# Output projection of a graph attention kernel: eight buffers, x behind the stores, weights and three tiles loaded earlier

## The diff under test

`project` gets eight buffers each for heads, reciprocals, x and y. x has a semaphore of its own, which only the add waits for, and a buffer's x is issued after the store of that buffer's y. The weight matrix and the heads of tiles 0, 1 and 2 are loaded by SyncE at the end of the last part of the attention, into `nat` buffers that are free there, ahead of the stores of the last pair of batches. `attend` gets the `early` record passed through; the wait for the copied weight matrix on TensorE stays ahead of the first tile.

```diff
+RINGS = 8
+EARLY_PAIRS = (3 * P * P) // (2 * N) + 1
...
+        early = Early(wo, nat[1][:, 0:H * P],
+                      [nat[0][:, 0:VC * P], nat[0][:, VC * P:2 * VC * P], nat[1][:, H * P:(H + VC) * P]],
+                      sem("wo_loaded"), [sem(f"heads_loaded{b}") for b in range(RINGS)])
...
             if part + 1 < PARTS:
                 load_adjacency(sp, part + 1, range(2))
+            else:
+                sp.wait_ge(turned, PARTS * RT * NG + START)
+                sp.dma_start(early.wo_raw, early.wo[:, :]).then_inc(early.wo_loaded, 16)
+                for b in range(2):
+                    sp.wait_ge(out_stored[b], 16 * CH * (HALF * (PARTS - 1) + EARLY_PAIRS) + START)
+                for n, buffer in enumerate(early.heads):
+                    sp.dma_start(buffer.rearrange("p (h g) -> p h g", g=P),
+                                 o_d.rearrange("h (r g) -> r h g", g=P)[n * P:(n + 1) * P]
+                                 ).then_inc(early.heads_loaded[n], 16)
             for b in range(2):
                 store(HALF - 1, b)
...
-            sp.dma_start(wo_raw, wo[:, :]).then_inc(wo_loaded, 16)
-            def load(quad, b, rows=P):
-                i = quad * 4 + b
+            def load_heads(n, b):
+                i = n * RINGS + b
                 sp.wait_ge(turned, i + 1)
+                sp.dma_start(heads[b], o_rows[bass.ds(i * P, P), :, :]).then_inc(loaded[b], 16)
+            def load_x(n, b, rows=P):
+                i = n * RINGS + b
                 sp.wait_ge(added, i + 1)
-                sp.dma_start(heads[b], o_rows[bass.ds(i * P, P), :, :]).then_inc(loaded[b], 16)
-                sp.dma_start(x_in[b][0:rows, :], x[bass.ds(i * P, rows), :]).then_inc(loaded[b], 16)
+                sp.dma_start(x_in[b][0:rows, :], x[bass.ds(i * P, rows), :]).then_inc(x_loaded[b], 16)
...
-            for b in range(4):
-                load(0, b)
-            with sp.Fori(1, QUADS) as quad:
-                for b in range(4):
-                    load(quad, b)
-                    store(quad - 1, b)
+            for b in range(len(ready.heads), RINGS):
+                load_heads(0, b)
+            for b in range(RINGS):
+                load_x(0, b)
+            with sp.Fori(1, ROUNDS) as n:
+                for b in range(RINGS):
+                    load_heads(n, b)
+                    store(n - 1, b)
+                    load_x(n, b)
...
-                dve.wait_ge(loaded[b], (quad + 1) * 32)
+                dve.wait_ge(loaded[b], (n + 1) * 16)
...
+                dve.wait_ge(x_loaded[b], (n + 1) * 16)
-                dve.wait_ge(y_stored[b], quad * 16 + START)
+                dve.wait_ge(y_stored[b], n * 16 + START)
```

More of the change, by code:

```diff
@@ L1 @@
 from contextlib import ExitStack
+from dataclasses import dataclass
 import concourse.bass as bass
@@ L97, in build @@
                 banks, flatp, acc)
-        attend(nc, sem, adj, qk_d, shift_d, v_d, o_d, bias, nat + nat_more, keys, queries, values, xd, xg, attended, ident,
+        early = Early(wo, nat[1][:, 0:H * P],
+                      [nat[0][:, 0:VC * P], nat[0][:, VC * P:2 * VC * P], nat[1][:, H * P:(H + VC) * P]],
+                      sem("wo_loaded"), [sem(f"heads_loaded{b}") for b in range(RINGS)])
+        attend(nc, sem, early, adj, qk_d, shift_d, v_d, o_d, bias, nat + nat_more, keys, queries, values, xd, xg, attended, ident,
                small, flag, scores, banks, flatp, acc)
         used[0] = 0
-        project(nc, sem, carve, x, wo, o_d, out, ident, banks, flatp, acc)
+        project(nc, sem, carve, x, out, o_d, early, ident, banks, flatp, acc)
 def prepare(nc, sem, carve, x, wq, wk, wv, qk_d, qnorm_d, v_d, o_d, shift_d, nat, keys, ident, small, flag,
@@ L412, in _ @@
             nc.vector.tensor_tensor(piece_c, shift_rest[:, :], piece_b, ALU.subtract).then_inc(shift_piece, 1)
+@dataclass
+class Early:
+    wo: object
+    wo_raw: object
+    heads: list
+    wo_loaded: object
+    heads_loaded: list
 class Path:
@@ L481, in before, with attend @@
         return self.kind[:t].count(kind)
-def attend(nc, sem, adj, qk_d, shift_d, v_d, o_d, bias, nat, keys, queries, values, xd, xg, attended, ident, small,
+def attend(nc, sem, early, adj, qk_d, shift_d, v_d, o_d, bias, nat, keys, queries, values, xd, xg, attended, ident, small,
            flag, scores, banks, flatp, acc):
     fast, general = Path("fast", True), Path("general", False)
-    args = (adj, qk_d, shift_d, v_d, o_d, bias, nat, keys, queries, values, xd, xg, attended, ident, small, scores,
+    args = (early, adj, qk_d, shift_d, v_d, o_d, bias, nat, keys, queries, values, xd, xg, attended, ident, small, scores,
             banks, flatp, acc)
@@ L527, in _, with attention_programs @@
             either(dve, "vector")
-def attention_programs(nc, sem, path, adj, qk_d, shift_d, v_d, o_d, bias, nat, keys, queries, values, xd, xg,
+def attention_programs(nc, sem, path, early, adj, qk_d, shift_d, v_d, o_d, bias, nat, keys, queries, values, xd, xg,
                        attended, ident, small, scores, banks, flatp, acc):
@@ L933, in value_band, with project @@
     return flat.rearrange("(y c) -> y c", c=VROW)[:, 0:NT * VC]
-def project(nc, sem, carve, x, wo, o_d, out, ident, banks, flatp, acc):
-    wo_raw = carve(H * P)
+def project(nc, sem, carve, x, out, o_d, ready, ident, banks, flatp, acc):
+    wo_raw, heads = ready.wo_raw, [buffer.rearrange("p (h g) -> p h g", g=P) for buffer in ready.heads]
+    heads += [carve(VC * P).rearrange("p (h g) -> p h g", g=P) for _ in range(RINGS - len(heads))]
+    wo_loaded, loaded = ready.wo_loaded, ready.heads_loaded
     wo_t = carve(H * P).rearrange("p (h o) -> p h o", o=P)
-    heads = [carve(VC * P).rearrange("p (h g) -> p h g", g=P) for _ in range(4)]
     heads_t = [carve(H * P).rearrange("p (h r) -> p h r", r=P) for _ in range(2)]
-    recip = [carve(P) for _ in range(4)]
-    x_in = [carve(P) for _ in range(4)]
-    y = [carve(P) for _ in range(4)]
+    recip = [carve(P) for _ in range(RINGS)]
+    x_in = [carve(P) for _ in range(RINGS)]
+    y = [carve(P) for _ in range(RINGS)]
     o_rows = o_d.rearrange("h (r g) -> r h g", g=P)
-    wo_loaded, wo_turned, wo_ready = sem("wo_loaded"), sem("wo_turned"), sem("wo_ready")
-    loaded = [sem(f"heads_loaded{b}") for b in range(4)]
+    wo_turned, wo_ready = sem("wo_turned"), sem("wo_ready")
+    x_loaded = [sem(f"x_loaded_again{b}") for b in range(RINGS)]
     inverted, divided, turned, copied = sem("inverted"), sem("divided"), sem("heads_turned"), sem("heads_copied")
     summed, added = sem("summed"), sem("added")
-    y_stored = [sem(f"y_stored{b}") for b in range(4)]
-    FOUR, TWO = 4, 2
-    QUADS = NT // 4
+    y_stored = [sem(f"y_stored{b}") for b in range(RINGS)]
+    TWO = 2
+    ROUNDS = NT // RINGS
     rows_of = lambda i: P if i < NT - 1 else LAST
@@ L958, in all_tiles @@
         def all_tiles(engine, tile):
-            with engine.Fori(0, QUADS) as quad:
-                for b in range(4):
-                    tile(quad, b)
-            for b in range(NT - 4 * QUADS):
-                tile(QUADS, b)
+            with engine.Fori(0, ROUNDS) as turn_no:
+                for b in range(RINGS):
+                    tile(turn_no, b)
+            for b in range(NT - RINGS * ROUNDS):
+                tile(ROUNDS, b)
         @block.sync
         def _(sp):
-            for s, credit in ((turned, FOUR), (added, FOUR), (copied, TWO), (summed, TWO)):
+            for s, credit in ((turned, RINGS), (added, RINGS), (copied, TWO), (summed, TWO)):
                 sp.sem_inc(s, credit)
@@ L982, in store @@
-            def store(quad, b, rows=P):
-                i = quad * 4 + b
-                sp.wait_ge(added, i + 1 + FOUR)
-                sp.dma_start(out[bass.ds(i * P, rows), :], y[b][0:rows, :]).then_inc(y_stored[b], 16)
-            for b in range(4):
-                load(0, b)
-            with sp.Fori(1, QUADS) as quad:
-                for b in range(4):
-                    load(quad, b)
-                    store(quad - 1, b)
-            for i in range(4 * QUADS, NT + 4):
-                if i < NT:
-                    load(i // 4, i % 4, rows_of(i))
-                store(i // 4 - 1, i % 4, rows_of(i - 4))
@@ L997, in _, with store @@
-            for b in range(4):
-                sp.wait_ge(y_stored[b], 16 * len(range(b, NT, 4)) + START)
+                sp.dma_start(x_in[b][0:rows, :], x[bass.ds(i * P, rows), :]).then_inc(x_loaded[b], 16)
+            def store(n, b, rows=P):
+                i = n * RINGS + b
+                sp.wait_ge(added, i + 1 + RINGS)
+                sp.dma_start(out[bass.ds(i * P, rows), :], y[b][0:rows, :]).then_inc(y_stored[b], 16)
+            for b in range(len(ready.heads), RINGS):
+                load_heads(0, b)
@@ new lines, in _ @@
+            for b in range(RINGS):
+                load_x(0, b)
+            with sp.Fori(1, ROUNDS) as n:
+                for b in range(RINGS):
+                    load_heads(n, b)
```

(38 more changed lines are left out.)

## What the kernel has to compute

```python
h = jnp.maximum(_layernorm(x, axis=-1), 0.0)          # x: (3327, 128)
q = (h @ Wq.T).reshape(d, n, heads)                   # likewise k, v; 8 heads, d = 128
a = jnp.einsum('dnh,dmh->dnm', q, k) * scale + adj + adj
a = softmax(a, axis=2)
out = jnp.einsum('dnm,dmh->dnh', a, v).reshape(n, heads * d)
return x + out @ Wo.T                                 # the last part of the kernel
```

## Baseline

| what | before |
|---|---|
| median of three runs | 10620.28 us (10618.99 to 10620.83) |
| profiled execution, its own time | 10620.12 us |
| span of the profile | 10618.3 us |
| mean granted TensorE clock | 0.986 of full speed |
| PE / DVE / ACT / POOL busy, share of the span | 96% / 97% / 95% / 59% |
| last copy of the attention (L744) begins | 10497.92 us |
| `Wo` load issued by the projection | 10504.93 us |

### Its profile

The page is one execution under the profiler, slowest core; times in us unless marked ns, Lnnn a source line. Parts: engine busy times, 40 slices in busy tenths (PEclk is TensorE's granted clock), DMA queues, the critical chain, the costliest instruction groups (busy, mean ns, idle before and its releaser), DMA issues. The chain is left out here.

```text
span 10618.3 us, 531157 instructions
## 1 busy us (share of the span) xinstructions
PE 10153.8 (96%) x215026; PEld 5337.7 (50%) x215026; DVE 10292.6 (97%) x11098; ACT 10130.7 (95%) x7127; POOL 6211.8 (59%) x3135
## 2 busy tenths in 40 slices
PE   6699999999899999999989999999998999999998
PEld 3355555555455555555545555555544555555555
DVE  8799999999999999999989999999998999999997
ACT  5699999999899999999989999999998999999996
POOL 4366666666456666666646666666654666666663
PEclk9799999999999999999999999999999999999999
DMA  8311111111211111111121111111111111111113
GB/s 265 104 40 39 38 39 40 39 38 39 76 35 39 38 40 40 38 38 40 40 71 39 38 40 40 39 38 40 40 55 55 38 40 40 38 38 40 40 38 92
DMA packets 326849, 531.76 MB, mean 50 GB/s; under 512 B 40035, under 2 KB 282218, under 8 KB 319978
## 3 DMA queue, kind: packets, MB, share of 16 engines
q1 hardware_dynamic: 326762, 530.47, 15.0%
HBM read 437.44 MB, written 92.87 MB: 50 GB/s over the span
## 5 line engine op out<-in xcount | busy, mean ns | idle before, releaser
L755 DVE TENSOR_TENSOR arena<-scores,arena 128x832 f32<-128x832 f32 x10240 | 9725.5, 1017 | 103.4 <-PE scores L680 38.8
L832 POOL TENSOR_TENSOR arena<-arena 128x832 f32<-128x832 f32 x3072 | 6094.0, 1984 | 4132.6 <-ACT arena L812 4132.6
L806 ACT ACTIVATE arena<-arena 128x2496 f32<-128x2496 f32 (+1 forms) x3584 | 7770.2, 2183 | 63.0 <-DVE arena L755 42.8
L680 PE MATMUL scores<-queries,keys 75*32 75x512 bf16 (+1 forms) x106496 | 7042.6, 340 | 124.4 <-ACT arena L812 79.8
L701 PE MATMUL acc<-arena,values 128*9 128x208 f32 x106496 | 7007.4, 339 | 3.4 <-ACT arena L806 2.3
L680 PEld LDWEIGHTS scores<-queries,keys 75*32 75x32 bf16 x106496 | 2436.2, 95 | 2844.6 <-DVE arena L755 1250.9
L701 PEld LDWEIGHTS acc<-arena,values 128*9 128x9 f32 x106496 | 2632.3, 90 | 2009.0 <-ACT arena L806 266.6
L812 ACT ACTIVATE arena<-scores 128x832 f32<-128x832 f32 x3072 | 2615.7, 851 | 22.6 <-PE scores L680 21.9
L657 PE MATMUL scores<-ident,nat 128*128 128x128 f32 x384 | 64.2, 342 | 182.5 <-ACT nat L790 97.0
L744 DVE COPY attended_sb<-acc 105x208 f32<-105x208 f32 x512 | 187.0, 365 | 13.8 <-PE acc L701 13.8
L234 POOL TENSOR_TENSOR arena<-nat,arena 128x1024 bf16<-128x1024 f32 x52 | 110.8, 2131 | 144.0 <-ACT arena L316 144.0
(11 more groups left out here) (79 smaller groups left out, 757.6 us busy)
## 6 DMA issues: line engine op xcount, KB each, us to landing
keys<-qk_pieces SPq DMA_DIRECT2D x1536, 156.0 KB
queries<-qk_pieces SPq DMA_DIRECT2D x1536, 39.0 KB
values<-values SPq DMA_DIRECT2D x512, 117.0 KB, 4.9
qk_pieces<-arena SPq DMA_DIRECT2D x13, 3072.0 KB, 14.9
attended<-attended_sb SPq DMA_DIRECT2D x2048, 7.3 KB
values<-arena SPq DMA_DIRECT2D x26, 1152.0 KB, 7.1
nat<-in_adj SPq DMA_DIRECT2D x16, 1663.5 KB, 17.6
arena<-attended SPq DMA_DIRECT2D x26, 576.0 KB, 4.2
```

Of the source, the lines that this page charges most:

```text
L680: last = nc.tensor.matmul(scores[QR * c:QR * (c + 1), path.slot(t), a:a + w], keys[b][:, t * P + QR * c:t * P + QR * (c + 1)], queries[b][ ...
L755: nc.vector.tensor_tensor(xd[:, path.buffer(b, t), :], scores[:, path.slot(t), 0:W], bias[:, t, :], ALU.add).then_inc(biased, 1)
L806: nc.scalar.activation(e, e, ACT.Exp).then_inc(exped, 1)
L832: nc.gpsimd.tensor_tensor(e[:, :], e[:, :], bias[:, t, :], ALU.mult).then_inc(factored, 1)
```

## Measured

The edit hardly moved the run time (-0.21%).

The kernel takes 10596.34 us, the median of 14 runs (10593.99 to 10598.8), against 10618.97 us before (14 runs, 10617.32 to 10622.67). The ratio is 0.9979, 95% interval 0.9970 to 0.9987: faster by 0.13 to 0.30%. The profiled execution took 10595.57 us; its span is 10592.8 us. The medians differ by 22.6 us and the spans of the two profiled executions by 25.5: single executions scatter by a few microseconds, so the traces serve for the parts and the medians for the whole.

A forecast was written before the change was run, and what follows sets the result against it. The prediction took a loop through four buffers to bound the closing projection. Last add at 10517 + 2.5 + 25 x 2.8 = 10589.5, not 10613.32, same 5 us store: about 24 us less, 10,596 us, range 10,588 to 10,607.

The forecast's parts named there:

- a loop through four buffers: Closing projection before the change: the load of tile i+4 waits for the add of tile i; 3.74 us a tile.
- The pace: Closing projection with eight buffers: TensorE sets 2.8 us a tile, over 25 steps from first to last add.
- The start: Start of the projection: first reciprocal some 6 us sooner than 10510.96, first add near 10517.
- The hold-up: Start of the projection: x of tile 0 queues behind five head tiles, 2.95 MB, about 11 us.
- The stall: After the first add: two or three microseconds, entered as 2.5, as VectorE divides tile 3.
- The attention, said hardly to change: Some 10,498 us ahead of the projection: early loads are four transfers on queues 4% busy, so it hardly changes.
- The way to slower: After the block boundary: 16.6 MB move at 150 GB/s, 111 us, ending near 10,629 us; chance of slower 0.02.

## Afterwards

### Why the prediction was right

The forecast was 10,596 us and the measured median is 10596.34 us. The mechanism held: a four-buffer loop was the bound, and without it TensorE is. That the number came out within half a microsecond is luck: three sizes and one premise were off, between 1.0 and 3.3 us each, and nearly cancelled. The ratio, 0.21% faster with an interval of 0.13 to 0.30%, does not tell whether the gain is over 0.2%, to which the forecast gave a chance of 0.70.

**What bounded the projection.** The prediction read a loop through four buffers: the load of tile i+4 waits for the add of tile i, and VectorE must divide tile i+4 before it adds tile i+2. That is the main cause of the outcome. Before, two tiles took 7.30 us in such a turn; after, first to last add fell from 93.38 to 68.18 us (3.74 to 2.73 us a tile), 25.2 of the 25.5 us by which the spans differ. With the rings made eight and nothing else changed, the kernel took 10593.7 us, 0.9978 of its before, at 2.67 us a tile. So the depth of the rings alone ends the loop's hold and gives the gain. What the prediction did not see is that depth is one of two ways out. With four buffers and the rest of the change the tile took 2.78 us and the kernel 10590.4 us: heads that leave before the next add let three tiles pass in a turn, and the reciprocals' waits for data fell from 41.5 us (12.7 of it at the first tile) to 2.6. x's own semaphore by itself left 3.44 us a tile and 10609.8 us; the earlier release was not tried by itself, so its part is by elimination.

**The pace.** Forecast 2.8 us, set by TensorE. TensorE does set it, busy 29.95 us of 30, but at 2.667 us on average, where the forecast had read a single step of 2.77 in the kernel before and rounded it up. With transposes of 0.87 to 0.94 and a multiplication of 1.79 us in the chain, a step takes 2.71 us, and the last, which has no transposes in it, 1.79. Over 25 steps that is 3.3 us less than forecast, 1.0 of it from the last step alone.

**The start.** Forecast: first reciprocal 6 us sooner (measured 5.4), but x of tile 0 held up behind five head tiles, first add near 10517 and then a stall of 2.5 us. The hold-up was real and was larger: SyncE's five issues of heads took 6.69 us, x was issued at 10513.00, and the first add came at 10519.64, 2.6 us later than forecast. Of these, 1.4 are the later end of the attention (below) and 1.2 the hold-up itself. The stall cost 1.5 us (68.18 less 25 steps of 2.667), 1.0 less than forecast. With x of tiles 0 to 2 issued in front of those heads the first add came 15.00 us after the attention's last copy, not 20.28, and the kernel took 10588.8 us. Together: +1.4 + 1.2 - 1.0 - 3.3 is the 1.7 us by which the last add, 10587.82, came ahead of the forecast 10589.5.

The Trainium skill's "DMA: Bandwidth & Descriptors", section "Queues, rings and completion order", says that on each DMA engine the descriptors of an issuer's ring are consumed in ring order. The trace agrees: the 64 KB of x, issued right behind the heads of tile 7, landed 6.4 us after their issue, where the median of all such loads of x is 3.5 us, and with x in front the wait was gone.

**The attention, said hardly to change.** Its last copy began 1.44 us later in the profiled run, and all of that arose behind the early loads: an earlier copy, ahead of them, began at 10464.15, against 10464.28 before. TensorE waited where it leaves the last pair loop, just as the early loads, which kept the transfers over 90% busy, came to their end. The waits of TensorE from 10474 to 10490 of the kernel after (L729 multiplies by the values), and VectorE's wait that follows from its timeline:

```profile
PE acc L729 <- issue: 1.1, 1, 1.1
```

```profile
10482.27 2.89 DVE L783 TENSOR_TENSOR arena<-scores,arena 128x832 f32<-128x832 f32 x3 [1.62 <-PE scores L708]
```

With the early loads TensorE waited 1.1, 0.6 and 0.5 us there in three kernels; in the three without them (before, eight buffers alone, x's semaphore alone) it did not. The likely cause is code that comes late. The traces record transfers of 16 KB on a queue named `instruction`; in the three kernels with early loads the next of them starts 9.3, 8.7 and 8.6 us after the one ahead of the loads, in the order of the waits, and in the other three 6.0 us. At the exit of the same loop one part earlier, where two loads of 1.66 MB of the bias are under way in every kernel, the gaps are 8.5 to 9.5 us and the waits grow with them from none to 1.1 us, the longest in the kernel before. So a large load at such an exit can do it, and not the early loads as such; no run changed this alone.

The prediction read the early loads as free because the queues were 4% busy. As built, with x behind the heads, they bring nothing that these runs can measure: the kernel with eight buffers alone is at 0.9978 of its before (0.9969 to 0.9987) and the whole change at 0.9979 (0.9970 to 0.9987). With x of the first tiles in front they do: 10588.8 us against 10593.7 for eight buffers alone on the same chip.

**The way to slower** was that more transfers in flight would slow one another to 150 GB/s. They moved 279 and 264 GB/s in the windows from 10530 to 10540 and to 10570, more than the 194 of the kernel before, so it did not come. (Its 16.6 MB leave out x and y of the three early tiles, some 0.4 MB.)

### What to carry to other kernels

Where an engine that works in order must consume a load before it can do the step that releases the next load, count the tiles that pass in one turn of that loop and divide the turn's time by them: that is the loop's pace, and the kernel goes by it only while it is slower than the slowest engine. More buffers and an earlier release both raise the count, and here one of them was enough. Here a preload paid only when the last operand of the first tile was there too, so issue small operands that are needed first ahead of large ones that are needed later. Idle queues do not make a preload free: look at what else the engines wait for in the stretch where it lands.

### What the runs showed of the hardware

- Issuing transfers costs the issuer time once they pile up: SyncE took about 0.4 us for one issue of 576 KB of heads, and 6.69 us for five in a row with nothing to wait for; the first two of these took 1.06 us together and the last two 3.84.
- After 5.56 us of idle time TensorE's eight transposes took 1.97 us where they take 1.04 to 1.09 at the full clock. The windows of the kernel after (us, PE, PEld, DVE, ACT, POOL, PEclk, DMA share, GB/s) give a granted clock of 0.50 of full speed, 1.2 GHz, right behind the idle stretch, and 1.00, 2.4 GHz, from 10530 on; so TensorE also lost time behind the stall, and not only in it.

```profile
10522.00:10524.00 2.00, 1.90 (x9) 1.90 (x10) 1.97 (x4) 0.00 (x0) 0.00 (x0) 0.50 0.92 256
10524.00:10530.00 6.00, 6.00 (x51) 5.97 (x50) 3.62 (x6) 2.03 (x2) 0.00 (x0) 0.90 0.74 213
10530.00:10540.00 10.00, 10.00 (x92) 9.94 (x91) 8.73 (x12) 4.05 (x4) 0.00 (x0) 1.00 0.99 279
```
